# WKV stage of a decoder layer: own terms by a second exponential, products with ctx on GpSimd, tile 1 summed ahead of its turn, and one pair's outputs moved

### What is the reference?

```python
x = layernorm(x + attn(x, ...))           # 16 heads with decays, gate, Wo
x = layernorm(x + wkv(time_decay, time_first, k=x, v=ctx))
x = layernorm(x + ffn(x, w_fc, w_proj))   # ternary weights, exact gelu

def wkv(time_decay, time_first, k, v):    # per channel, over 256 tokens
    w, u = -exp(time_decay), time_first
    # aa, bb: decayed sums of exp(k) * v and exp(k) of the tokens before t
    # (pp, a running maximum, only keeps the exponentials in range)
    y_t = (aa + exp(u + k_t) * v_t) / (bb + exp(u + k_t))     # own term: exp(u + k_t)
    aa, bb = exp(w) * aa + exp(k_t) * v_t, exp(w) * bb + exp(k_t)
```

### What was edited?

- The own terms come from a second exponential on ScalarE, `own` = exp(x1 + own_bias), instead of from `ek` and `ev` times exp(time_first). TensorE's products with identity and diagonals for tile 0 go; on VectorE one addition per half gives `den` and one gives `num`, for both tiles.
- The products with ctx, `ev` = ek * ctx and own * ctx, are made on GpSimd.
- Tile 1: VectorE subtracts the (negated) quotient from the turned `x1` and TensorE turns the sum, in the middle of `proj(1)`. Before, TensorE wrote `x1` again and added the quotient by products with the negated identity, behind `proj(1)`.
- Pair 4's outputs for tile 1 leave the stage of the pairs and come behind `mix_last(1)`; head 1 of pair 5's outputs for tile 1 comes behind the turn of tile 0, and so do four of the sixteen column sums. Pair 4's split weights and values get memory of their own for that, part of it where the decays of the first heads were.
- Orders on ScalarE and VectorE: `x2_rows(0)` behind tile 1's inverses; `split_h(0)` and `split_h(1)` behind the misses of tile 1.
- The absolute sums of the FFN weights write into `tern`, no longer into one scratch tile, and don't wait for one another.

The diff, cut to its core:

```diff
         wo_lo = sb("wo_lo", [P, 2, HID], F32R, att)
-        decays = sb("decays", [P, HEADS, SEQ], F32, att)
+        early_heads = ExitStack()
+        decays = sb("decays", [P, HEADS, SEQ], F32, early_heads)
+        early_heads.close()
+        wo_late_hi = sb("wo_late_hi", [P, 2, HID], F32R, att)
+        wo_late_lo = sb("wo_late_lo", [P, 2, HID], F32R, att)
+        u_late_lo = sb("u_late_lo", [P, 2, SEQ], F32R, att)
+        sb("later_decays", [P, HEADS - 2 * LATE - 2, SEQ], F32, att)
         x_hi = sb("x_hi", [P, KT, SEQ], F32R, att)
...
+            if p == LATE:
+                return wo_late_hi[:, :, :], wo_late_lo[:, :, :]
             return (wo_hi[:, :, :], wo_lo[:, :, :]) if p < LAST - 1 else parts(*WO_PLACE[p])
...
+            if p == LATE:
+                return u_late_hi[:, :, :], u_late_lo[:, :, :]
             if p < LAST - 1:
             return [both[:, :, 0:SEQ] for both in parts(*U_PLACE[p])]
+        def home_free(engine, p):
+            if p > LATE:
+                engine.wait_ge(wo_done, LATE)
+            elif p and p != LATE:
+                engine.wait_ge(wo_done, p)
...
-            def outputs(p, tiles=range(BT)):
+            def outputs(p, tiles=range(BT), heads=range(2)):
                 pe.wait_ge(wo_split, p + 1)
-                for i in range(2):
+                for i in heads:
                     pe.wait_ge(u_ok, 2 * p + i + 1)
...
                     project(p, V)
-                    if p == LAST - 1:
+                    if p - 1 in (LATE, LAST - 2):
                         outputs(p - 1, (0,))
...
             squares_over_heads(1, sq_sum)
-            outputs(LAST - 2, (1,))
+            outputs(LAST - 2, (1,), (0,))
...
+            def turn_sum():
+                for c in range(KT):
+                    pe.wait_ge(r_summed, c // 2 + 1)
+                    last = nc.tensor.transpose(sc[:, 1, c * P:(c + 1) * P], num[:, c, tokens(1)], ident[:, :])
+                last.then_inc(r_turned, 1)
             def turn_normed(t):
                 turn(pj[:, t, :], xn[:, t, :], xn_turned)
-            def with_own(to, states, states_ok, own, half):
-                for c in (2 * half, 2 * half + 1):
-                    pe.wait_ge(states_ok, c + 1)
-                    o = to[half][:, (c - 2 * half) * P:(c - 2 * half + 1) * P]
-                    mm(o, ident[:, :], states[:, c, 0:P], start=True, stop=False)
-                    last = mm(o, diag_eu[:, c, :], own[:, c, 0:P], start=False, stop=True)
-                return last
-            def denominator(half):
-                pe.wait_ge(x1_raw, 1)
-                pe.wait_ge(diag_ok, KT)
-                pe.wait_ge(edges, 2)
-                with_own(DEN, bb, bb_ok, ek, half).then_inc(den_summed, 1)
-            def numerator(half):
-                pe.wait_ge(masked, PAIRS + 1)
-                pe.wait_ge(ev_ok, half + 1)
-                with_own(NUM, aa, aa_ok, ev, half).then_inc(num_summed, 1)
...
             turn(pj[:, 0, :], x1[:, 0, :], x1_turned)
+            outputs(LAST - 2, (1,), (1,))
             mix_last(1)
-            denominator(0)
-            denominator(1)
-            numerator(0)
+            outputs(LATE, (1,))
             squares_over_heads(1, sq)
+            column_sums(0, 4)
             last_output(1, HI)
-            numerator(1)
-            last_output(1, LO)
             pe.wait_ge(gate_done, PAIRS + 1)
             x1_again(0)
+            last_output(1, LO)
             add_wkv(0, 0)
             add_wkv(0, 1)
-            column_sums(0, FT).then_inc(col_done, 1)
+            column_sums(4, FT).then_inc(col_done, 1)
             turn_normed(0)
             turn(pj[:, 1, :], x1[:, 1, :], x1_turned)
-            x1_again(1)
...
-            def proj(s, between=None):
+            def proj(s, between=None, at=2 * STEP_TILES - 2):
                 t = s // TILE_STEPS
                 for n, (f, h, start, stop) in enumerate(h_parts(s)):
-                    if between and n == 2 * STEP_TILES - 2:
+                    if between and n == at:
                         between()
...
             add_h_sums(1)
-            proj(1)
-            add_wkv(1, 0)
-            add_wkv(1, 1)
+            proj(1, between=turn_sum, at=STEP_TILES)
             add_h_sums(2)
...
             nc.scalar.preload_act_table_set("natural_log_exp_and_others")
-            act.wait_ge(bias_ok, 2)
+            act.wait_ge(bias_ok, 3)
...
                        bias=k_bias[:, c:c + 1]).then_inc(ek_ok, 1)
+                for c in (2 * half, 2 * half + 1):
+                    fn(own[:, c, tokens(t)], pj[:, t, c * P:(c + 1) * P], ACT.Exp,
+                       bias=own_bias[:, c:c + 1]).then_inc(own_ok, 1)
...
                 r = unit(rec, t, half)
-                if t:
-                    act.wait_ge(den_ok, 2 * half + 2)
-                    fn(r, unit(den, t, half), ACT.Ln).then_inc(ln_ok, 1)
-                else:
-                    act.wait_ge(den_summed, half + 1)
-                    fn(r, DEN[half].rearrange("p (k c) -> p k c", k=2), ACT.Ln).then_inc(ln_ok, 1)
+                act.wait_ge(den_ok, unit_no(t, half))
+                fn(r, unit(den, t, half), ACT.Ln).then_inc(ln_ok, 1)
                 act.wait_ge(ln_ok, unit_no(t, half))
...
             exponentials(1, 1)
-            x2_rows(0)
             inverse(1, 0)
             inverse(1, 1)
+            x2_rows(0)
             nc.scalar.preload_act_table_set(GELU)
...
             ts(k_bias[:, :], neg_u[:, :], U_FREE, 0.0, ALU.add, ALU.min).then_inc(bias_ok, 1)
+            dve.wait_ge(bias_ok, 2)
+            tt(own_bias[:, :], k_bias[:, :], neg_u[:, :], ALU.subtract).then_inc(bias_ok, 1)
             split_w(0, G)
...
-            def with_own(to, states_of, own, done, t, c):
-                stt(to[:, c, tokens(t)], own[:, c, tokens(t)], eu[:, c:c + 1], states_of[:, c, tokens(t)], ALU.mult,
-                    ALU.add).then_inc(done, 1)
             def key_states(t, half):
...
             def denominator(t, half):
-                for c in (2 * half, 2 * half + 1):
-                    dve.wait_ge(bb_ok, KT * t + c + 1)
-                    with_own(den, bb, ek, den_ok, t, c)
-            def weighted_values(t, half):
-                dve.wait_ge(ek_ok, 2 * unit_no(t, half))
-                tt(unit(ev, t, half), unit(ek, t, half), unit(xt, t, half), ALU.mult).then_inc(ev_ok, 1)
+                dve.wait_ge(bb_ok, KT * t + 2 * half + 2)
+                dve.wait_ge(own_ok, 2 * unit_no(t, half))
+                if t == 0:
+                    dve.wait_ge(edges, 2)
+                tt(unit(den, t, half), unit(bb, t, half), unit(own, t, half), ALU.add).then_inc(den_ok, 1)
...
             def numerator(t, half):
-                for c in (2 * half, 2 * half + 1):
-                    dve.wait_ge(aa_ok, KT * t + c + 1)
-                    with_own(num, aa, ev, num_ok, t, c)
...
-            def summed_half(banks, half):
-                return banks[half].rearrange("p (k c) -> p k c", k=2)
-            def diagonals():
-                dve.wait_ge(eu_ok, 1)
-                dve.wait_ge(ident_ok, 1)
-                for c in range(KT):
-                    ts(diag_eu[:, c, :], ident[:, :], eu[:, c:c + 1], None, ALU.mult).then_inc(diag_ok, 1)
+                n = unit(num, t, half)
+                dve.wait_ge(aa_ok, KT * t + 2 * half + 2)
+                dve.wait_ge(own_value_ok, unit_no(t, half))
+                tt(n, n, unit(aa, t, half), ALU.add).then_inc(num_ok, 1)
...
                 dve.wait_ge(rec_ok, unit_no(t, half))
-                sums = unit(den, t, half) if t else summed_half(DEN, half)
-                tt(unit(den, t, half), sums, unit(rec, t, half), ALU.mult).then_inc(miss_ok, 1)
+                tt(unit(den, t, half), unit(den, t, half), unit(rec, t, half), ALU.mult).then_inc(miss_ok, 1)
...
                 n = unit(num, t, half)
-                if t:
-                    dve.wait_ge(num_ok, 2 * half + 2)
-                else:
-                    dve.wait_ge(num_summed, half + 1)
+                dve.wait_ge(num_ok, unit_no(t, half))
                 dve.wait_ge(gain_ok, unit_no(t, half))
-                tt(n, n if t else summed_half(NUM, half), unit(rec, t, half), ALU.mult).then_inc(wkv_ok, 1)
+                tt(n, n, unit(rec, t, half), ALU.mult).then_inc(wkv_ok, 1)
+            def sum_with_input(half):
+                n = unit(num, 1, half)
+                dve.wait_ge(wkv_ok, unit_no(1, half))
+                dve.wait_ge(x1_turned, 2)
+                tt(n, pj[:, 1, half * SEQ:(half + 1) * SEQ].rearrange("p (k c) -> p k c", k=2), n,
+                   ALU.subtract).then_inc(r_summed, 1)
...
             root_mean_square(0)
-            diagonals()
             x1_rows(0)
...
             key_states(0, 0)
+            denominator(0, 0)
             key_states(0, 1)
-            weighted_values(0, 0)
-            dve.wait_ge(edges, 2)
+            denominator(0, 1)
+            gate_last(1)
```

(47 more changed lines are left out.)

### What does the profiler show before the change?

One profiled execution on the slowest core, in us unless ns is written; L12 is line 12 of the kernel. 1 busy time (PEld: TensorE's weight loads), 2 busy tenths in 40 slices (PEclk: granted clock), 3 DMA queues, 4 the chain that ended last, 5 costly groups with the idle time before them and its releaser, 6 DMA issues.

```text
span 198.2 us, 3971 instructions; the slowest of 8 cores (195.3 to 198.2 us)
## 1 busy us (share of the span) xinstructions
PE 188.2 (95%) x1564; PEld 170.6 (86%) x1564; DVE 143.7 (72%) x249; ACT 128.2 (65%) x208; POOL 17.9 (9%) x31
## 2 busy tenths in 40 slices
PE   7599999999999999999999999999999999999970
PEld 7599999999899999989999999999888688568730
DVE  0485696952857998968925798677759698776893
ACT  2399826836999928994779984575343389456601
POOL 5000000020002002001100200200201300111021
PEclk9969999999999999999999999999999999999996
DMA  6799999999999883997996000000000000000002
GB/s 129 209 310 327 350 325 324 336 316 335 334 275 309 257 297 99 276 310 302 279 289 282 5 0 0 3 2 0 0 0 3 0 3 0 3 0 5 0 0 106
DMA packets 8081, 31.72 MB, mean 160 GB/s; under 512 B 1024, under 2 KB 1024, under 8 KB 7040
## 3 DMA queue, kind: packets, MB, share of 16 engines
q1 hardware_dynamic: 7776, 31.20, 49.6%
q10 hardware_dynamic: 288, 0.28, 0.4%
HBM read 30.95 MB, written 0.52 MB: 159 GB/s over the span
## 4 chain that ended last, share of the span: by engine, by line
PE 86%; DMA 4%; DVE 3%; issue 3%; ACT 2%; POOLq 0%; POOL 0%; SPq 0%; DVEq 0%; ACTq 0%
PE pj L402 42%; PE y L673 4%; PE y L461 4%; PE y L460 4%; PE y L462 4%; DMA xt<-x_t 4%; PE ot L433 3%; PE sc L411 3%; PE pj L354 2%; PE pj L645 2%; PE misc L645 2%; PE misc L528 2%; PE sc L412 2%; PE ot L434 2%; PE misc L402 1%
## 5 line engine op out<-in xcount | busy, mean ns | idle before, releaser
L402 PE MATMUL pj<-x_hi,w_hi 128*128 128x256 f32 x176 | 50.5, 295 | 0.0
L402 PE MATMUL pj<-x_hi,w_lo 128*128 128x256 f32 x176 | 48.6, 283 | 0.0
L402 PE MATMUL pj<-x_lo,w_hi 128*128 128x256 f32 x176 | 48.6, 283 | 0.0
L1035 DVE TENSOR_TENSOR w_lo<-raw,w_hi 128x1024 fp32r<-128x1024 f32 x31 | 38.0, 1253 | 8.3 <-ACT w_hi L790 8.2
L402 PEld LDWEIGHTS pj<-x_hi,w_hi 128*128 128x128 f32 x176 | 33.9, 197 | 0.0
L402 PEld LDWEIGHTS pj<-x_lo,w_hi 128*128 128x128 f32 x176 | 33.2, 191 | 0.0
L402 PEld LDWEIGHTS pj<-x_hi,w_lo 128*128 128x128 f32 x176 | 33.1, 191 | 0.0
L790 ACT ACTIVATE w_hi<-raw 128x1024 fp32r<-128x1024 f32 (+1 forms) x29 | 29.4, 1038 | 1.1 <-DMA raw<-w_pairs 1.1
L1082 DVE SCALAR_TENSOR_TENSOR tern<-wf,thr,tern 128x1024 f16<-128x1024 f32 x16 | 20.3, 1279 | 2.2 <-ACT tern L806 2.2
L1458 POOL TENSOR_TENSOR sq_sum<-sq_sum,sq 128x512 f32<-128x512 f32 x6 | 7.8, 1300 | 115.7 <-ACT sq L752 115.7
L806 ACT ACTIVATE tern<-wf,thr 128x1024 f16<-128x1024 f32 x16 | 17.9, 1144 | 0.0
(11 more groups left out here) (243 smaller groups left out, 400.4 us busy)
## 6 DMA issues: line engine op xcount, KB each, us to landing
raw<-w_pairs SPq DMA_DIRECT2D x39, 512.0 KB, 10.7
wf<-w_ffn SPq DMA_DIRECT2D x8, 1024.0 KB, 10.4
raw<-w_pairs SPq DMA_DIRECT2D x2, 256.0 KB, 6.1
xr<-x_rows SPq DMA_DIRECT2D x1, 512.0 KB, 16.1
xt<-ctx_t SPq DMA_DIRECT2D x1, 512.0 KB, 16.9
out<-y_out SPq DMA_DIRECT2D x2, 256.0 KB, 2.0
xt<-x_t ACTq DMA_DIRECT2D x1, 256.0 KB, 4.5
xt<-x_t SPq DMA_DIRECT2D x1, 256.0 KB, 7.3
```

The costliest lines, as they stand in the source:

```text
L402: last = mm(bank[:, half * SEQ:(half + 1) * SEQ], a, b, start=i == 0, stop=i == len(order) - 1)
L1035: tt(lo, part(p, j), hi.bitcast(F32), ALU.subtract).then_inc(w_split, 1)
```

### How long did it take before?

| what | us |
|---|---|
| median of 3 runs | 198.73 (198.43 to 198.84) |
| profiled execution: its time; span of the slowest core | 199.97; 198.2 |
| spans of the eight cores | 195.3 to 198.2 |
| TensorE busy, share of the span | 188.2 (95%) |
| VectorE | 143.7 (72%) |
| ScalarE | 128.2 (65%) |
| GpSimd | 17.9 (9%) |
| mean granted TensorE clock of the slowest core | 0.984 |
| chain that ended last: TensorE | 86% |

### What was expected?

TensorE was taken to set the end nearly everywhere, except tile 0's WKV stretch, bound by VectorE's chain. Sum: 198.73 - 1.4 + 0.3 - 0.45 = 197.2 us, range 196.3 to 198.3.

### What happened to the run time?

Change in run time: +1.5%.

The changed kernel takes 201.73 us (median of 4 runs, 201.27 to 201.99) against 198.59 us for the kernel before (4 runs, one more than ahead of the prediction): ratio 1.0148, 95% interval 1.0124 to 1.0172. It is 3.1 us slower; 197.2 us was forecast.

What follows compares the result with a forecast made beforehand.

Steps and rivals of the forecast that it cites:

- the sum of VectorE's chain: Tile 0's WKV stretch, turned x1 to last quotient: added additions and exponential wait, less two ctx products, about 0.8 us longer.
- additions at about 0.4 us for a half: Tile 0's WKV stretch: VectorE's gained additions were priced at about 0.4 us for each half.
- about 0.8 us longer: Net growth claimed for VectorE's chain in tile 0, from the turned x1 to the last quotient.
- 0.9 to 1.2 us: TensorE's expected wait for the first split of h, a net loss of about 0.3 us.
- 0.8 and 0.3: Tile 0's VectorE chain about 0.8 us longer; about 0.3 us net lost at TensorE's wait for the split of h.
- The prediction's own worst case: GpSimd's slow ctx products delay both tiles' value states, each chain over 1 us longer: 199.3 us; slower by over 0.2%: 0.06.
- the outputs moved out of the pair stage: Six products of pair 4, tile 1, leave the TensorE-bound head-pair stage, at 0.23 us each: about 1.4 us earlier.
- head 1 of pair 5 another 0.7 us: Its outputs move behind the turn of x1 of tile 0, so that turn starts about 0.7 us sooner.
- The moved work was hidden in the gap: Tile 0's WKV stretch: VectorE's chain sets the end, so TensorE's moved products cost nothing and the 1.4 us are kept.
- Tile 1's turned sum: Four products with the negated identity (0.89 us) become four turns, each recorded as one instruction: about 0.45 us saved.

### Why was the prediction wrong?

- Main cause, shown: GpSimd's products with ctx slow VectorE down while they run. Beside them a pair of scans in tile 0 took 1.76 us and not 0.73, an addition 0.77 and not 0.42. From the turn of x1 of tile 0 to the first output product of the FFN the kernel before took 21.44 us and the changed one 25.70. With the products left out it took 22.36; with them made by GpSimd but read by nobody, 25.70 again. So GpSimd's eight instructions cost 3.34 us on the chain that sets the end, without anyone waiting for their results. The Trainium skill (SBUF — State Buffer, Who interferes with whom) states that a VectorE instruction with two SBUF inputs contends with a GpSimd instruction that reads SBUF. The traces agree, for additions (0.42 against 0.77 us) and for scans (0.73 against 1.75 us a pair).
- The step that failed was the sum of VectorE's chain: "additions at about 0.4 us for a half", "about 0.8 us longer", with nothing for what GpSimd's work does to VectorE's. It took the prices of rows in which GpSimd was idle for a stretch in which the change makes it work. Measured, the time from the end of the turn to the last quotient of tile 0 grew from 7.0 to 9.7 us, 2.7 us and not 0.8; with GpSimd's products left out it grew to 8.0 us. The same error sat in tile 1: TensorE waited 2.4 us ahead of the first sums of h where 0.9 to 1.2 us were forecast, and 0.73 us without the products. With GpSimd's products gone the forecast of both tiles was good: about 1.1 us more were expected there in all (0.8 and 0.3), 0.92 were measured.
- The prediction's own worst case (GpSimd's products take long and hold up the value states, 199.3 us) named the right engine and the wrong way. The products took 0.84 to 0.96 us each, about twice the 0.42 us of VectorE, and VectorE waited for none of them; what grew was VectorE's own work beside them.
- Not foreseen, and shown for the stage: TensorE's clock. After the 2.4 us wait four of eight cores ran the next stage in 8.9 to 9.1 us and not 7.51, at a granted clock of 0.81 on core 3. With the wait filled by ten unused products all cores took 7.51 us, in both executions traced. The Trainium skill (TensorE: Matmul & The Clock Gate, What's actually happening) says that TensorE's clock follows how busy it has been recently and is the lower one when it has been idle, which agrees. Its part of the total is an estimate: in the four runs of the changed kernel the slowest core had a span of 199.2 to 199.9 us and the slowest with a mean clock of 0.994 or more 198.3 to 198.6, so without the fall the end would come 0.8 to 1.5 us earlier.
- Not foreseen, measured, mechanism open: the time outside the spans. Time less the longest span is 1.66 to 1.79 us in all runs of the kernel before and of the variants without GpSimd products, and 2.01 to 2.15 us in every run of every kernel with them. That is about 0.35 us of the 3.1.
- Right: the outputs moved out of the pair stage saved 1.4 us (1.37 from the weight sum in pair 3 to the one in pair 6, on core 1) and head 1 of pair 5 another 0.7 us ahead of the turn (0.69). The moved work was hidden in the gap: without GpSimd's products the time from the turn to the first FFN product was 14.09 us, as before. Tile 1's turned sum gave 0.6 us (8.13 to 7.51) where 0.45 were forecast.

The account, by stages of core 1: -1.37 - 0.69 + 4.27 - 0.62 + 0.05 = +1.6 us on a core whose clock holds, and 0.35 us outside the span, together +2.0 us. With 0.8 to 1.5 us for the fall of the clock, the estimate above, that is +2.8 to +3.5 us; measured were +3.1. What lies ahead of the first mark, and the larger gain of five cores in the pair stage (up to 1.1 us), are left out of this sum.

### What carries over to other kernels?

An elementwise operation moved from VectorE to GpSimd is not off the chain if VectorE works on SBUF operands beside it: here eight products on GpSimd cost the chain 3.3 us in slowed scans and additions, and with the products made by VectorE itself the chain was 0.9 us shorter than that (24.8 against 25.7 us). Price VectorE's rows from a stretch in which GpSimd is as busy as it will be, and move work to GpSimd where VectorE idles. And a wait on TensorE can cost more than its length (here 2.4 us of waiting and up to 1.6 us behind it): look at the granted clock behind it, on every core, since the slowest one sets the time.

### What did the runs show of the hardware?

- Beside GpSimd's products not all of VectorE's instructions slow down alike: a pair of scans over 127 columns went from 0.73 to 1.75 us (2.4 times), a pair over 128 columns from 0.85 to 1.75 us, an addition over 256 columns from 0.42 to 0.77 us (1.8 times). GpSimd had 0.84 to 0.96 us for the same product that VectorE made in 0.42. ScalarE's exponentials kept their 0.63 to 0.66 us a pair.
- A wait of 2.4 us was enough for TensorE to lose its full clock on 4 of 8 cores of one execution (5 of 8 in the kernel with unread products), and behind one of 1.85 us 5 of 8 lost it in the kernel with the products on VectorE; waits of 0.73 us at the same place (without products) did it on none of 16, nor did the 0.25 us left of the wait when ten unused products of TensorE filled it (none of 16).
- In every run of a kernel with the eight GpSimd products the part of the time outside the spans was about 0.35 us longer; what does it is open.
